# Sort stage of a gated mixture-of-experts layer: one-hots of a slot's eight choices by one 16-bit compare

## The chip, the cores and the metric

The kernel runs on one NeuronCore of one Trainium2 chip. The metric is device time in microseconds (us) of one launch. The kernel before was run three times: 846.76 us is the median, 845.94 and 850.07 us the lowest and the highest. The rows further down come from one more execution of it, under the hardware profiler, which took 846.99 us.

## The reference

The reference does two things with 2048 tokens of 512 numbers. First, a gated network with four experts chosen by the token's number (its weights are the context, 512 x 512 for each expert). Then a mixture of 32 small experts (512 to 192 to 512), of which each token uses the eight with the highest scores:

```python
x = x + jnp.tanh(g_xattn[0]) * _L0_xattn_ref(_layernorm(x, axis=-1), itok, ctx, ctx, ctx)
x = x + jnp.tanh(g_ffn[0]) * _L0_ffn_ref(_layernorm(x, axis=-1), wg, w1, v1, w2)
...
scores = jax.nn.softmax(x @ wg.T, axis=-1)
weights, idx = jax.lax.top_k(scores, K)
flat_e = idx.reshape(-1)
flat_t = jnp.repeat(jnp.arange(T), K)
order = jnp.argsort(flat_e)
t_s = flat_t[order]
xs = x[t_s]
```

The change is in what stands for `argsort` and `x[t_s]`: the making of the list that says which token is computed at which place of which expert's tiles.

## The kernel before

The program is written engine by engine, with semaphores set by hand; each engine's instructions run in the order in which they stand there. There are four stages.

1. Sorting the tokens by the four experts of the first network, and turning the context into bf16 pairs (`CT`).
2. The first network in 19 slots (`XT`) of 128 tokens (`x_rounds`), with the scores, the eight best and the gates of the second.
3. The sort stage. `mm` marks for each of the 128 partitions, 19 slots and 32 experts whether a token was chosen. VectorE works out for each slot and each of its eight choices (`K`) the place that the token gets in the sorted list: `m_pos`, split by `halves` into the tile's number `m_col` (0 to 163, `ML` is 164) and the row in the tile `m_lo` (0 to 127). The list itself, 128 rows by 164 tiles, is made by TensorE: for each slot and choice one matmul of a one-hot of the row (128 x 128, stationary) with a one-hot of the tile that carries the token's number (128 x 164, moving), 152 in all, added up in `pu[0]` (`place`, line 747). VectorE writes the tile one-hots by a compare with `iota_h` and a product with `x_list` (`onehots`, line 1114). ScalarE writes the other side, not as one-hots, but as a sign function of row minus place (`steps`, line 600), so that the sums come out as steps; one more matmul with `halfdiff` (line 758) takes the differences and so the list.
4. The second network, 148 tiles here (`m_rounds`): GpSimd gathers the rows of each tile by the list (line 454), three engines compute, GpSimd adds the results to the output by indirect DMA (line 467).

The slots of the sort stage are taken in this order on every engine: seven written out (`slots_before`), then groups of four in a loop. VectorE runs one group, 11 slots so far, then the tables that steer stage 4 (`tile_tables`, `tile_words`, lines 1079 to 1108), then the last two groups, 8 slots. Inside `tile_tables` it waits for a small matmul (line 753), which TensorE has in its order after the first 11 slots. The buffers `loh` and `colh` are a ring of four slots (`SORT_RING`), laid over `CT`: a slot's one-hots may be written when TensorE has used those of four slots before (`s_hotused`).

After the last matmul, VectorE copies the sums (line 1124), TensorE takes the differences, VectorE copies the list (line 1126), puts a spare row's number where no token stands (`unfilled`, lines 931 and 932), and hands the first four columns to GpSimd (line 1128), whose first gather starts stage 4.

At the start of the kernel, VectorE makes `halfdiff` out of `edge` and the identity, in four vector instructions and one more (lines 885 to 887, 920 and 921), the last two of them just before it copies the list of stage 2 (line 925).

Of the kernel before, what the change touches and what calls it, by code (L numbers as in the profile page):

```python
# [22 lines left out]
ACT = mybir.ActivationFunctionType  # L23
AX = mybir.AxisListType.X

P = 128
# [7 lines left out]
XT = T // P + XE - 1  # L34
# [3 lines left out]
ML = MT + 4  # L38
# [38 lines left out]
def at_least(eng, sem, value):  # L77

    if not (isinstance(value, int) and value <= 0):
        eng.wait_ge(sem, value)  # L80


def program(nc, x, itok, ctx4, g_x, g_f, wg, w1, v1, w2, out):
# [4 lines left out]
    with ExitStack() as ctx:  # L88
        def sb(name, shape, dt=F32):
            return ctx.enter_context(nc.sbuf_tensor(name, shape, dt))  # L90

        def sem(names):
            got = [ctx.enter_context(nc.semaphore(n)) for n in names.split()]
            return got if len(got) > 1 else got[0]
# [14 lines left out]
        halfdiff = sb("halfdiff", [P, P])  # L109
        edge = sb("edge", [P, 2, P])  # L110
# [75 lines left out]
        m_col = sb("m_col", [P, XT * K])  # L186
        m_lo = sb("m_lo", [P, XT * K])

        where = CT[:, :, :, :, :].rearrange("p e h k d -> p (e h k d)").bitcast(FP16)
        loh = where[:, 0:SORT_RING * K * P].rearrange("p (k n) -> p k n", n=P)  # L190
        colh = where[:, SORT_RING * K * P:SORT_RING * K * (P + ML)].rearrange("p (k n) -> p k n", n=ML)
# [10 lines left out]
        m_sums = sb("m_sums", [P, ML])  # L202
        m_list = sb("m_list", [P, ML])
# [58 lines left out]
        s_mlo, s_hotlo, s_hot, s_hotused, s_mlist, s_mdiff, s_mready, s_eready = sem("mplaces steps_low onehots_high onehots_used mlist mdifference mlist_ready experts_ready")  # L262
# [40 lines left out]
        def slots_before(step):  # L303
            for t in range(SORT_PEEL):
                step(At(None, t))

        def slot_groups(eng, step, first, last):
            with eng.Fori(first, last) as i:
                for c in range(SORT_PEEL, SORT_PEEL + SORT_RING):
                    step(At(i, c, SORT_RING))  # L310
# [178 lines left out]
        def _(act):  # L489
# [105 lines left out]
            def steps(sl):  # L595


                at_least(act, s_hotused, sl.plus(1 - SORT_RING).n * K)
                for k in range(K):
                    act.activation(loh[:, sl.mod(SORT_RING) * K + k], iota_h[:, 0:P], ACT.Sign, scale=-1.0,  # L600
                                   bias=m_lo[:, dyn(sl.n * K + k, 1)]).then_inc(s_hotlo, 1)

            act.wait_ge(s_mlo, 1)
            slots_before(steps)
            slot_groups(act, steps, 0, SORT_GROUPS)
# [7 lines left out]
        def _(pe):  # L613
# [128 lines left out]
            def place(sl, first=False, last=False):  # L742
                for k in range(K):
                    pe.wait_ge(s_hot, sl.n * K + (k + 1))
                    pe.wait_ge(s_hotlo, sl.n * K + (k + 1))
                    r = sl.mod(SORT_RING) * K + k
                    pe.matmul(pu[0][:, 0:ML], loh[:, r], colh[:, r], start=first and k == 0,
                              stop=last and k == K - 1).then_inc(s_hotused, 1)
# [8 lines left out]
            pe.wait_ge(s_mlist, 1)  # L757
            pe.matmul(pu[1][:, 0:ML], halfdiff[:, :], m_sums[:, :], start=True, stop=True).then_inc(s_mdiff, 1)
# [66 lines left out]
        def _(dve):  # L825
# [58 lines left out]
            for n, shift in ((0, 1.0), (1, 1.0 - P)):  # L884
                ins = dve.tensor_scalar(edge[:, n], iota_f[:, 0:P], shift, part_f[:, 0:1], ALU.add, ALU.is_equal)
            alone(s, ins)
            alone(s, dve.tensor_tensor(edge[:, 1], edge[:, 1], edge[:, 0], ALU.subtract))
# [9 lines left out]
            def halves(s, pos, posi, col, lo):  # L897

                alone(s, dve.tensor_copy(posi[:, 0], pos))
                dve.tensor_single_scalar(posi[:, 1], posi[:, 0], 7, ALU.logical_shift_right)  # L900
                alone(s, dve.tensor_single_scalar(posi[:, 2], posi[:, 0], P - 1, ALU.bitwise_and))
                dve.tensor_copy(col, posi[:, 1])
                alone(s, dve.tensor_copy(lo, posi[:, 2]))
# [16 lines left out]
            alone(s, dve.tensor_tensor(edge[:, 1], edge[:, 1], id_f[:, :], ALU.add))  # L920
            alone(s, dve.tensor_scalar(halfdiff[:, :], edge[:, 1], 0.5, None, ALU.mult))
# [129 lines left out]
            dve.tensor_scalar(m_lo[:, :], m_lo[:, :], 0.5, None, ALU.add).then_inc(s_mlo, 1)  # L1051
# [58 lines left out]
            def onehots(sl):  # L1110

                at_least(dve, s_hotused, sl.plus(1 - SORT_RING).n * K)
                for k in range(K):
                    dve.tensor_scalar(colh[:, sl.mod(SORT_RING) * K + k], iota_h[:, 0:ML], m_col[:, dyn(sl.n * K + k, 1)],
                                      x_list[:, dyn(sl.n, 1)], ALU.is_equal, ALU.mult).then_inc(s_hot, 1)

            slots_before(onehots)
# [6 lines left out]
            dve.tensor_copy(m_sums[:, :], pu[0][:, 0:ML]).then_inc(s_mlist, 1)  # L1124
            dve.wait_ge(s_mdiff, 1)
            alone(s, dve.tensor_copy(m_list[:, :], pu[1][:, 0:ML]))
            alone(s, unfilled(s, m_list, m_fix, m_row[:, 0:ML], ML))
# [84 lines left out]
```

## Time and profile before

| what | value |
|---|---|
| median of three runs | 846.76 us (845.94 to 850.07) |
| the profiled execution | 846.99 us, of which the trace's span is 845.2 us |
| busy in the span: TensorE, VectorE, ScalarE, GpSimd | 747.0, 573.9, 441.5, 527.0 us |
| chain of waits: share of TensorE | 50% |
| the sort stage's one-hots, first to last hand-over (lines 600 to 1128) | 197.3 to 249.7 us |
| matmuls, compares and step patterns of the stage | 152 each |

The span is what the profiler saw of the program; some 1.8 us of the execution lie outside it. Busy time is the union of an engine's instructions, and a matmul counts as busy until its result has been written, so a busy TensorE is not one that streams all the time. The stage that the change touches is a twentieth of the span.

### The profile page before, as it was taken

What the parts mean: (1) busy time and instruction counts of PE and PEld (TensorE: products, weight loads), DVE (VectorE), ACT (ScalarE), POOL (GpSimd) and SP (SyncE); (2) the same over time, 40 slices, a digit from 0 to 9 for tenths busy, and PEclk for the clock granted to TensorE, in tenths of its full rate; (3) what the DMA queues carried; (4) which work ended last, traced back from release to release, by engine and by line L of the source; (5) the groups of instructions that cost most, each with busy time, mean ns of one, the idle gap of its engine ahead of it and who ended that gap; (6) DMA issues with size and microseconds to landing.
All of it is one profiled execution on the core that took longest, in us unless ns stands there. A gap on an engine that the chain in (4) does not pass through costs nothing.

```text
span 845.2 us, 25125 instructions
## 1 busy us (share of the span) xinstructions
PE 747.0 (88%) x5315; PEld 462.2 (55%) x5409; DVE 573.9 (68%) x2049; ACT 441.5 (52%) x1116; POOL 527.0 (62%) x454
## 2 busy tenths in 40 slices
PE   5699999955677889999999999999999999999991
PEld 4456556542234555556665666656666656656650
DVE  8568888879885656676667566766667566666650
ACT  3567777746952444544455444544455455444430
POOL 1568888860013476667666676677677766767762
PEclk9899999975557999999999999999999999999996
DMA  6613322220007779989999999989999999898873
GB/s 214 201 63 103 115 102 98 107 102 14 1 12 214 166 160 230 220 201 223 232 225 208 248 217 210 208 200 246 225 210 220 235 233 209 199 247 163 152 146 50
DMA packets 84708, 144.37 MB, mean 171 GB/s; under 512 B 8864, under 2 KB 41632, under 8 KB 84672
## 3 DMA queue, kind: packets, MB, share of 16 engines
q0 software_dynamic: 38272, 97.20, 53.3%
q1 hardware_dynamic: 46400, 46.76, 17.4%
q8 instruction: 14, 0.23, 0.1%
q14 instruction: 22, 0.18, 0.1%
HBM read 94.32 MB, written 49.61 MB: 170 GB/s over the span
## 4 chain that ended last, share of the span: by engine, by line
PE 50%; issue 6%; DMA 4%; ACT 2%; DVE 1%; DVEq 1%; ACTq 1%; POOL 1%; POOLq 0%
PE bank L657 27%; PE bank L766 6%; PE bank L798 4%; DMA out_rows<-cstage,s_i 3%; PE bank L802 3%; PE bank L799 3%; PE bank L801 3%; PE bank L787 2%; PE bank L797 2%; ACT wsp L558 2%; DMA xg<-table,g_i 1%; POOL out_rows L467 1%; DVEq L317 1%; DVE wsp L1135 0%; DVE guT L1158 0%
## 5 line engine op out<-in xcount | busy, mean ns | idle before, releaser
L467 POOL DMA_INDIRECT out_rows<-cstage,s_i x148 | 240.1, 1622 | 137.5 <-ACT s_i L566 54.5
L657 PE MATMUL bank<-wsp,xT 128*128 x1776 | 315.1, 328 | 6.3 <-issue 5.5
L657 PEld LDWEIGHTS bank<-wsp,xT 128*128 128x128 f16 x1776 | 168.4, 98 | 104.5 <-issue 9.7
L454 POOL DMA_INDIRECT xg<-table,g_i x152 | 152.2, 1002 | 116.3 <-DVE g_i L1128 59.4
L1169 DVE SCALAR_TENSOR_TENSOR th<-sil,gw,bank 128x192 f32<-128x192 f32 x148 | 61.2, 413 | 188.2 <-ACT sil L573 181.2
L573 ACT ACTIVATE sil<-bank 128x192 f32<-128x192 f32 x148 | 48.3, 326 | 164.0 <-PE bank L657 159.1
L578 ACT ACTIVATE guhl<-th 128x192 bf16<-128x192 f32 x148 | 53.6, 362 | 109.5 <-DVE th L1169 109.5
L1142 DVE COPY xT<-bank 128x1024 f16<-128x1024 f16 x150 | 102.5, 684 | 9.8 <-PE bank L766 9.8
L565 ACT ACTIVATE cstage<-bank 128x512 f32<-128x512 f32 x148 | 87.1, 589 | 33.5 <-PE bank L802 33.5
L766 PE MATMUL bank<-id_h,xg 128*128 128x128 f16 x1200 | 92.6, 221 | 13.4 <-DMA xg<-table,g_i 13.4
L1135 DVE TENSOR_TENSOR wsp<-wst,wsp (+1 forms) x160 | 99.1, 684 | 0.1
L766 PEld LDWEIGHTS bank<-id_h,xg 128*128 128x128 f16 x1200 | 80.1, 99 | 34.2 <-DMA xg<-table,g_i 8.9
L558 ACT ACTIVATE wsp<-wst (+1 forms) x160 | 92.5, 618 | 1.0
L798 PE MATMUL bank<-wsp,guT 128*128 x148 | 56.3, 381 | 6.2 <-DVE guT L1158 1.8
L657 PE MATMUL bank<-CT,xT 128*128 x220 | 52.9, 388 | 4.1 <-ACT xT L526 3.7
L787 PEld LDWEIGHTS bank<-id_b,guhl 128*128 128x128 bf16 x444 | 37.3, 98 | 35.0 <-DVE guhl L1174 0.3
L1158 DVE COPY guT<-bank 128x384 bf16<-128x384 bf16 x148 | 51.8, 350 | 6.8 <-PE bank L787 6.6
L799 PE MATMUL bank<-wsp,guT 128*128 x148 | 56.3, 381 | 0.0
L801 PE MATMUL bank<-wsp,guT 128*128 x148 | 56.3, 381 | 0.0
L802 PE MATMUL bank<-wsp,guT 128*128 x148 | 56.3, 381 | 0.0
L657 PE MATMUL bank<-CT,guT 128*128 x216 | 51.7, 379 | 2.3 <-ACT guT L518 1.7
L600 ACT ACTIVATE CT<-iota_h,m_lo 128x128 f16<-128x128 f16 x152 | 44.6, 385 | 10.7 <-DVE m_lo L1051 8.8
(228 smaller groups left out, 1051.7 us busy)
## 6 DMA issues: line engine op xcount, KB each, us to landing
wst<-in_L_ffn_w SPq DMA_DIRECT2D x32, 384.0 KB
wst<-in_L_ffn_v SPq DMA_DIRECT2D x32, 384.0 KB
wst<-in_L_ffn_w SPq DMA_DIRECT2D x32, 256.0 KB
wst<-in_L_ffn_w SPq DMA_DIRECT2D x64, 128.0 KB
cstage<-in_ctx SPq DMA_DIRECT2D x4, 1024.0 KB, 6.3
xg<-table,g_i POOLq DMA_INDIRECT x152
out_rows<-cstage,s_i POOLq DMA_INDIRECT x148
xg<-in_x,x_from POOLq DMA_INDIRECT x22, 3.8
```

Of the source, the lines that this page charges most:

```text
L454: pool.indirect_dma_start(hrow_w[:, r], None, table, bass.IndirectOffsetOnAxis(ap=g_i[:, r:r + 1], axis=0))\
L467: pool.indirect_dma_start(out, bass.IndirectOffsetOnAxis(ap=s_i[:, r:r + 1], axis=0), ysb[:, r], None, compute_op=ALU.add).then_inc(s_add[ ...
L558: act.activation(wsp[:, dyn(e % SLOTS, 1), 0, at], wst[:, dyn(e % 2, 1), at], ACT.Copy).then_inc(s_whi, 1)
L565: act.activation(ysb[:, t.mod(4)], py[t.mod(2)][:, :], ACT.Copy).then_inc(s_y, 1)
L657: mm_ = pe.matmul(dst, lhs[:, (part * KD + k) * P:(part * KD + k + 1) * P], weights(w, k), start=first and k == 0 and (part, w) == (0, 0), ...
L766: last = pe.transpose(tp[b][:, c * P:(c + 1) * P], hrow[:, t.mod(4), c * P:(c + 1) * P], id_h[:, :])
L798: pe.matmul(py[b][:, :], a, w2_(P, 1, 0), start=False, stop=False)
L799: pe.matmul(py[b][:, :], lo, w2_(P, 0, 0), start=False, stop=False)
L801: pe.matmul(py[b][:, :], c, w2_(P, 0, 1), start=False, stop=False)
L802: pe.matmul(py[b][:, :], c, w2_(P, 1, 1), start=False, stop=True).then_inc(s_md, 1)
L1135: dve.tensor_tensor(wsp[:, dyn(e % SLOTS, 1), 1, at], wst[:, dyn(e % 2, 1), at], wsp[:, dyn(e % SLOTS, 1), 0, at], ALU.subtract).then_inc( ...
L1142: dve.tensor_copy(hT[:, b], tp[b]).then_inc(s_hte, 1)
```

## The change

- `onehots` on VectorE now writes, for a slot, both sides, by two instructions: a compare of `grid` (each number repeated eight times, 16-bit) with the slot's eight `m_lo`, 128 x 8 = 1024 columns, and one with its eight `m_col`, 164 x 8 = 1312 columns. The eight choices lie side by side, innermost. `m_lo` and `m_col` are 16-bit.
- `ids` on ScalarE multiplies the row one-hots of a slot by the token numbers (1024 columns, into a second ring), in place of eight step patterns.
- ScalarE writes `grid` (1312 columns) ahead of that, when the first network is through.
- `place` on TensorE reads one choice of a slot by a step of eight elements, 16 bytes, in the stationary and in the moving operand.
- The matmul with `halfdiff`, the two copies around it and the instructions that made `halfdiff` are gone; `unfilled` reads the list from PSUM. The addition of 0.5 to `m_lo` is gone, and the shift in `halves` keeps the sign.

```diff
@@ -106,8 +106,6 @@
         id_h = sb("id_h", [P, P], FP16)
         id_b = sb("id_b", [P, P], BF16)
         before = sb("before", [P, P])
-        halfdiff = sb("halfdiff", [P, P])
-        edge = sb("edge", [P, 2, P])
         ones = sb("ones", [P, XT * E])
         power = sb("power", [P, 2])
         zero_row = sb("zero_row", [P, ROW // 2], U32)
@@ -183,12 +181,14 @@
         m_off = sb("m_off", [P, 2, E])
         m_pos = sb("m_pos", [P, XT, K])
         m_posi = sb("m_posi", [P, 3, XT * K], I32)
-        m_col = sb("m_col", [P, XT * K])
-        m_lo = sb("m_lo", [P, XT * K])
+        m_col = sb("m_col", [P, XT * K], FP16)
+        m_lo = sb("m_lo", [P, XT * K], FP16)
 
         where = CT[:, :, :, :, :].rearrange("p e h k d -> p (e h k d)").bitcast(FP16)
-        loh = where[:, 0:SORT_RING * K * P].rearrange("p (k n) -> p k n", n=P)
-        colh = where[:, SORT_RING * K * P:SORT_RING * K * (P + ML)].rearrange("p (k n) -> p k n", n=ML)
+        at_col, at_grid = 2 * SORT_RING * K * P, SORT_RING * K * (2 * P + ML)
+        loh = where[:, 0:at_col].rearrange("p (h t n k) -> p h t n k", h=2, n=P, k=K)
+        colh = where[:, at_col:at_grid].rearrange("p (t n k) -> p t n k", n=ML, k=K)
+        grid = where[:, at_grid:at_grid + ML * K].rearrange("p (n k) -> p n k", k=K)
         e_col = sb("e_col", [E, 4])
         e_coli = sb("e_coli", [E, 2, 2], I32)
         e_tiles = sb("e_tiles", [E, 2])
@@ -199,8 +199,6 @@
         e_over = sb("e_over", [E, 2])
         e_clash = sb("e_clash", [E, 1])
         e_hot = sb("e_hot", [E, ML])
-        m_sums = sb("m_sums", [P, ML])
-        m_list = sb("m_list", [P, ML])
         m_fix = sb("m_fix", [P, ML])
         m_row = sb("m_row", [P, ML + 2], I32)
         t_exp = sb("t_exp", [P, ML])
@@ -259,7 +257,7 @@
         s_ex, s_exm, s_rden, s_g, s_mm, s_sr = sem("exp_done expm rden_done gates_done mask_done row_stored")
         s_ms, s_mcnt, s_msum, s_ecol, s_ebase, s_ecmp, s_eid = sem("msort mcounts msums ecol ebase ecmp eid_done")
         s_ehot, s_eclash = sem("ehot eclash_done")
-        s_mlo, s_hotlo, s_hot, s_hotused, s_mlist, s_mdiff, s_mready, s_eready = sem("mplaces steps_low onehots_high onehots_used mlist mdifference mlist_ready experts_ready")
+        s_grid, s_hotlo, s_hotid, s_hot, s_hotused, s_mready, s_eready = sem("grid_done onehots_low onehots_of_ids onehots_high onehots_used mlist_ready experts_ready")
         s_win, s_whi, s_wlo = sem("weights_in weights_high weights_low")
         s_hrow = sem("hrows0 hrows1 hrows2 hrows3")
         s_gi, s_si = sem("gather_index scatter_index")
@@ -592,17 +590,20 @@
             for n in range(WPART):
                 split_high(0, n)
 
-            def steps(sl):
-
-
+            act.wait_ge(s_mm2, XT)
+            act.activation(grid[:, :, :], iota_h[:, 0:ML].rearrange("p (n a) -> p n a", a=1).to_broadcast([P, ML, K]),
+                           ACT.Copy).then_inc(s_grid, 1)
+
+            def ids(sl):
+
+                r = sl.mod(SORT_RING)
+                act.wait_ge(s_hotlo, sl.plus(1).n)
                 at_least(act, s_hotused, sl.plus(1 - SORT_RING).n * K)
-                for k in range(K):
-                    act.activation(loh[:, sl.mod(SORT_RING) * K + k], iota_h[:, 0:P], ACT.Sign, scale=-1.0,
-                                   bias=m_lo[:, dyn(sl.n * K + k, 1)]).then_inc(s_hotlo, 1)
-
-            act.wait_ge(s_mlo, 1)
-            slots_before(steps)
-            slot_groups(act, steps, 0, SORT_GROUPS)
+                act.activation(loh[:, 1, r].rearrange("p n k -> p (n k)"), loh[:, 0, r].rearrange("p n k -> p (n k)"), ACT.Copy,
+                               scale=x_list[:, dyn(sl.n, 1)]).then_inc(s_hotid, 1)
+
+            slots_before(ids)
+            slot_groups(act, ids, 0, SORT_GROUPS)
             act.wait_ge(s_eready, 1)
             end = m_rounds(act, m_step, t_words[:, 2])
             y_out(end.plus(-2))
@@ -740,11 +741,11 @@
 
 
             def place(sl, first=False, last=False):
+                pe.wait_ge(s_hot, sl.plus(1).n)
+                pe.wait_ge(s_hotid, sl.plus(1).n)
                 for k in range(K):
-                    pe.wait_ge(s_hot, sl.n * K + (k + 1))
-                    pe.wait_ge(s_hotlo, sl.n * K + (k + 1))
-                    r = sl.mod(SORT_RING) * K + k
-                    pe.matmul(pu[0][:, 0:ML], loh[:, r], colh[:, r], start=first and k == 0,
+                    r = sl.mod(SORT_RING)
+                    pe.matmul(pu[0][:, 0:ML], loh[:, 1, r, :, k], colh[:, r, :, k], start=first and k == 0,
                               stop=last and k == K - 1).then_inc(s_hotused, 1)
 
             slots_before(lambda sl: place(sl, first=sl.c == 0))
@@ -754,8 +755,6 @@
             slot_groups(pe, place, SORT_HALF, SORT_GROUPS - 1)
             for sl in range(XT - SORT_RING, XT):
                 place(At(None, sl), last=sl == XT - 1)
-            pe.wait_ge(s_mlist, 1)
-            pe.matmul(pu[1][:, 0:ML], halfdiff[:, :], m_sums[:, :], start=True, stop=True).then_inc(s_mdiff, 1)
 
 
             def transpose_h(t):
@@ -881,10 +880,6 @@
 
 
 
-            for n, shift in ((0, 1.0), (1, 1.0 - P)):
-                ins = dve.tensor_scalar(edge[:, n], iota_f[:, 0:P], shift, part_f[:, 0:1], ALU.add, ALU.is_equal)
-            alone(s, ins)
-            alone(s, dve.tensor_tensor(edge[:, 1], edge[:, 1], edge[:, 0], ALU.subtract))
             dve.wait_ge(s_xcnt, 1)
             dve.wait_ge(s_xsum, 1)
             offsets(s, pg[:, 0:XE], pg[:, XE:2 * XE], x_tot, x_toti, x_off, x_run[:, :, TP - 1], x_cnt, XE, 0)
@@ -897,7 +892,7 @@
             def halves(s, pos, posi, col, lo):
 
                 alone(s, dve.tensor_copy(posi[:, 0], pos))
-                dve.tensor_single_scalar(posi[:, 1], posi[:, 0], 7, ALU.logical_shift_right)
+                dve.tensor_single_scalar(posi[:, 1], posi[:, 0], 7, ALU.arith_shift_right)
                 alone(s, dve.tensor_single_scalar(posi[:, 2], posi[:, 0], P - 1, ALU.bitwise_and))
                 dve.tensor_copy(col, posi[:, 1])
                 alone(s, dve.tensor_copy(lo, posi[:, 2]))
@@ -917,8 +912,6 @@
             dve.tensor_copy(x_expi[:, :], x_exp[0:1, (XE - 1) % 2]).then_inc(s_xexp, 1)
 
 
-            alone(s, dve.tensor_tensor(edge[:, 1], edge[:, 1], id_f[:, :], ALU.add))
-            alone(s, dve.tensor_scalar(halfdiff[:, :], edge[:, 1], 0.5, None, ALU.mult))
 
 
             dve.wait_ge(s_xlist, 1)
@@ -1048,7 +1041,6 @@
             alone(s, dve.tensor_scalar(m_pos[:, :, :], m_pos[:, :, :], -1.0, None, ALU.add))
             halves(s, m_pos[:, :, :].rearrange("p s k -> p (s k)"), m_posi, m_col[:, :], m_lo[:, :])
 
-            dve.tensor_scalar(m_lo[:, :], m_lo[:, :], 0.5, None, ALU.add).then_inc(s_mlo, 1)
 
 
             alone(s, dve.tensor_scalar(e_coli[:, 0], pg[0:E, 2 * E:2 * E + 2], float(P - 1), None, ALU.add))
@@ -1109,11 +1101,14 @@
 
             def onehots(sl):
 
+                r = sl.mod(SORT_RING)
+                of_slot = lambda m, n: m[:, dyn(sl.n * K, K)].rearrange("p (a k) -> p a k", a=1).to_broadcast([P, n, K])
+                at_least(dve, s_hotid, sl.plus(1 - SORT_RING).n)
+                dve.tensor_tensor(loh[:, 0, r], grid[:, 0:P], of_slot(m_lo, P), ALU.is_equal).then_inc(s_hotlo, 1)
                 at_least(dve, s_hotused, sl.plus(1 - SORT_RING).n * K)
-                for k in range(K):
-                    dve.tensor_scalar(colh[:, sl.mod(SORT_RING) * K + k], iota_h[:, 0:ML], m_col[:, dyn(sl.n * K + k, 1)],
-                                      x_list[:, dyn(sl.n, 1)], ALU.is_equal, ALU.mult).then_inc(s_hot, 1)
-
+                dve.tensor_tensor(colh[:, r], grid[:, :], of_slot(m_col, ML), ALU.is_equal).then_inc(s_hot, 1)
+
+            dve.wait_ge(s_grid, 1)
             slots_before(onehots)
             slot_groups(dve, onehots, 0, SORT_HALF)
             tile_tables()
@@ -1121,10 +1116,7 @@
             slot_groups(dve, onehots, SORT_HALF, SORT_GROUPS)
             dve.wait_ge(s_hotused, XT * K)
 
-            dve.tensor_copy(m_sums[:, :], pu[0][:, 0:ML]).then_inc(s_mlist, 1)
-            dve.wait_ge(s_mdiff, 1)
-            alone(s, dve.tensor_copy(m_list[:, :], pu[1][:, 0:ML]))
-            alone(s, unfilled(s, m_list, m_fix, m_row[:, 0:ML], ML))
+            alone(s, unfilled(s, pu[0][:, 0:ML], m_fix, m_row[:, 0:ML], ML))
             dve.tensor_copy(g_i[:, :], m_row[:, 0:4]).then_inc(s_gi, 1)
             dve.sem_inc(s_mready, 1)
 
```

On VectorE, from the last instruction ahead of the one-hots to the first of the tables (CT is the ring's memory, bank a PSUM bank). Before:

```order
L1073 TENSOR_SCALAR e_hot<-iota_f,e_col,e_clash 32x164
L1114 TENSOR_SCALAR CT<-iota_h,m_col,x_list 128x164 x32
L1114 TENSOR_SCALAR CT<-iota_h,m_col,x_list 128x164 [waits onehots_used]
L1114 TENSOR_SCALAR CT<-iota_h,m_col,x_list 128x164 x7
```

And of the change:

```order
L1065 TENSOR_SCALAR e_hot<-iota_f,e_col,e_clash 32x164
L1107 TENSOR_TENSOR CT<-CT,m_lo 128x1024 [waits grid_done]
L1109 TENSOR_TENSOR CT<-CT,m_col 128x1312
...
L1107 TENSOR_TENSOR CT<-CT,m_lo 128x1024 [waits onehots_of_ids]
L1109 TENSOR_TENSOR CT<-CT,m_col 128x1312 [waits onehots_used]
```

Eight compares of a slot became two; each waits for the ring's slot of four before, the first for ScalarE and the second for TensorE.

On the same engine, from the end of the loop over the slots to the hand-over to GpSimd. Before:

```order
L308 REGISTER_ALU
L308 COMPARE_AND_BRANCH
L1124 COPY m_sums<-bank 128x164
L1126 COPY m_list<-bank 128x164
L931 TENSOR_SCALAR m_fix<-m_list,spare_row 128x164
L932 SCALAR_TENSOR_TENSOR m_row<-m_list,m_fix 128x164
L1128 COPY g_i<-m_row 128x4
```

And of the change:

```order
L306 REGISTER_ALU
L306 COMPARE_AND_BRANCH
L924 TENSOR_SCALAR m_fix<-bank,spare_row 128x164 [waits onehots_used]
L925 SCALAR_TENSOR_TENSOR m_row<-bank,m_fix 128x164 [waits msort]
L1120 COPY g_i<-m_row 128x4 [waits msort]
```

The two copies left, and with them the wait for TensorE's matmul between them.

On ScalarE, from the first expert's weights to the loop. Before:

```order
L558 ACTIVATE wsp<-wst 128x512 [waits weights_in] x5
L600 ACTIVATE CT<-iota_h,m_lo 128x128 [waits mplaces]
L600 ACTIVATE CT<-iota_h,m_lo 128x128 x31
L600 ACTIVATE CT<-iota_h,m_lo 128x128 [waits onehots_used]
L600 ACTIVATE CT<-iota_h,m_lo 128x128 x7
```

And of the change:

```order
L556 ACTIVATE wsp<-wst 128x512 [waits weights_in] x5
L594 ACTIVATE CT<-iota_h 128x1312 [waits mm2_done]
L602 ACTIVATE CT<-CT,x_list 128x1024 [waits onehots_low] x4
L602 ACTIVATE CT<-CT,x_list 128x1024 [waits onehots_used,onehots_low] x3
L306 UNCONDITIONAL_BRANCH
```

The step patterns needed nothing of VectorE but the places; the scaled one-hots each wait for VectorE's compare.

## Rows read from the trace of the kernel before

**Rows 1.** Windows: busy PE, PEld, DVE, ACT, POOL (instructions), granted clock, DMA share, GB/s

```profile
205.00:221.00 16.00, 16.00 (x63) 6.39 (x62) 16.00 (x70) 16.00 (x56) 0.00 (x0) 0.50 0.01 2
...
231.80:247.20 15.40, 15.01 (x64) 6.61 (x64) 14.99 (x65) 11.34 (x36) 0.00 (x0) 0.50 0.01 2
...
263.00:267.00 4.00, 4.00 (x39) 2.84 (x38) 3.40 (x11) 3.51 (x8) 0.98 (x1) 1.00 0.01 2
```

**Rows 2.** Groups by line, 197 to 250 us: busy us, mean ns | idle before

```profile
L600 ACT ACTIVATE CT<-iota_h,m_lo 128x128 f16<-128x128 f16 x152 | 44.6, 385 | 10.7 <-DVE m_lo L1051 8.8 <-PE bank L747 1.8
L747 PE MATMUL bank<-CT 128*128 128x164 f16 x152 | 37.4, 313 | 7.8 <-ACT CT L600 7.8
L1114 DVE TENSOR_SCALAR CT<-iota_h,m_col,x_list 128x164 f16<-128x164 f16 x152 | 35.6, 309 | 0.3 <-issue 0.3
```

**Rows 3.** Timeline, one-hots and tables: start, length of the run of instructions, what

```profile
200.46 4.73 DVE L1114 TENSOR_SCALAR CT<-iota_h,m_col,x_list 128x164 f16<-128x164 f16 x20
...
204.87 27.53 ACT L600 ACTIVATE CT<-iota_h,m_lo 128x128 f16<-128x128 f16 x94
204.89 16.17 DVE L1114 TENSOR_SCALAR CT<-iota_h,m_col,x_list 128x164 f16<-128x164 f16 x69
...
220.98 0.31 DVE L1079 TENSOR_SCALAR t_exp<-bank 128x164 f32<-128x164 f32 x1
...
223.45 0.90 PE L753 MATMUL bank<-e_hot,ones 32*128 32x164 f32 x2
224.39 0.37 DVE L1086 SCALAR_TENSOR_TENSOR t_waits<-iota_f,m_tot,bank 1x164 int32<-1x164 f32 x1 [2.63 <-PE bank L753]
...
231.75 15.02 DVE L1114 TENSOR_SCALAR CT<-iota_h,m_col,x_list 128x164 f16<-128x164 f16 x64 [0.26 <-issue]
```

**Rows 4.** Timeline, from the last matmul to the first gather

```profile
247.17 0.33 DVE L1124 COPY m_sums<-bank 128x164 f32<-128x164 f32 x1 [0.41 <-PE bank L747]
...
247.56 0.92 PE L758 MATMUL bank<-m_sums,halfdiff 128*128 128x164 f32 x2 [0.42 <-DVE m_sums L1124]
...
248.87 0.30 DVE L931 TENSOR_SCALAR m_fix<-m_list,spare_row 128x164 f32<-128x164 f32 x1
...
249.57 0.17 DVE L1128 COPY g_i<-m_row 128x4 int32<-128x4 int32 x1
...
250.67 1.20 POOL L454 DMA_INDIRECT xg<-table,g_i  x1 [59.39 <-DVE g_i L1128]
```

**Rows 5.** Groups by line on VectorE, whole span

```profile
L1142 DVE COPY xT<-bank 128x1024 f16<-128x1024 f16 x150 | 102.5, 684 | 9.8 <-PE bank L766 9.8
...
L1158 DVE COPY guT<-bank 128x384 bf16<-128x384 bf16 x148 | 51.8, 350 | 6.8 <-PE bank L787 6.6
...
L910 DVE TENSOR_TENSOR x_colh<-x_colh,own_id 128x368 f16<-128x368 f16 x1 | 0.5, 541 | 0.0
```

**Rows 6.** Groups by line on ScalarE, whole span

```profile
L565 ACT ACTIVATE cstage<-bank 128x512 f32<-128x512 f32 x148 | 87.1, 589 | 33.5 <-PE bank L802 33.5
...
L518 ACT ACTIVATE guT<-bank 128x1024 bf16<-128x1024 bf16 x19 | 19.3, 1018 | 0.4 <-PE bank L700 0.4
```

**Rows 7.** Timeline: the same eight transposes at either clock

```profile
254.38 1.01 PE L766 MATMUL bank<-id_h,xg 128*128 128x128 f16 x8 [5.91 <-DMA xg<-table,g_i]
...
265.38 0.61 PE L766 MATMUL bank<-id_h,xg 128*128 128x128 f16 x8
```

**Rows 8.** Groups by line on VectorE: two sums over 64 columns

```profile
L895 DVE TENSOR_REDUCE x_pos<-x_run 128x16 f32<-128x64 f32 x1 | 0.3, 257 | 0.0
...
L861 DVE TENSOR_REDUCE x_cnt<-xm 128x4 f32<-128x64 f32 x1 | 0.2, 219 | 0.0
```

**Rows 9.** Timeline of the kernel's start: halfdiff, the first list, TensorE's wait

```profile
13.92 0.27 DVE L920 TENSOR_TENSOR edge<-edge,id_f 128x128 f32<-128x128 f32 x1
...
14.48 0.18 DVE L925 COPY x_list<-bank 128x23 f32<-128x23 f32 x1
...
16.64 4.84 PE L629 MATMUL bank<-id_f,cstage 128*128 128x128 f32 x24 [1.93 <-DVE CT L941]
```

## Prediction

> **What bounds the kernel now.** I went from the page's totals to the windows, since the change lies in one stage of some 50 us, then to the groups by line and the timeline of that stage. The windows [rows 1] show ScalarE and VectorE without a gap from 205 to 221 us, and TensorE "busy" all the time at a granted clock of 0.50, which is the 1.2 GHz level. That TensorE is not full: one matmul of 164 columns lasts 313 ns [rows 2], but at a column a cycle it streams for 164 / 1.2 GHz = 137 ns. What sets the pace is seen in the runs of [rows 3]. ScalarE writes 94 step patterns in 27.53 us, 293 ns each, and VectorE, which would take less, is held to it by the ring. After the tables ScalarE is ahead, and VectorE writes its 64 in 15.02 us, 235 ns each. So the first 11 slots go at ScalarE's pace, and the last 8 at VectorE's. Then comes a chain with nothing beside it: copy, matmul with halfdiff, copy, two instructions, hand-over, first gather [rows 4]. GpSimd had waited 59.39 us for it. Everything of the last 595 us starts from this hand-over, so I take a shift of it as a shift of the end, one for one.
>
> **Part one: VectorE's compares.** Eight instructions of 309 ns [rows 2] become two, over 1024 and 1312 columns. No row shows a two-operand instruction with all operands 16-bit. Two rows bound it. At the slow end stands line 910: 368 columns in 541 ns; its second operand, own_id, is 32-bit in the code. At the fast end stand the copies of lines 1142 and 1158, 16-bit on both sides: 1024 columns in 684 ns, 384 in 350 ns [rows 5]. Their slope is (684 - 350) / 640 = 0.52 ns a column over a fixed 150 ns; with the same fixed part line 910 comes to 1.06 ns a column. I take the fast end, because what sets line 910 apart, the 32-bit operand, is what the change removes. The Trainium skill, "VectorE: DVE Perf Modes", section "The perf-mode tier table", states that a tensor_tensor with all tensors 16-bit goes at two elements a cycle; no row here shows it, and the sum by the page would be the sum below. Consecutive instructions overlap: 309 - 235 = 74 ns of each is not paid. A slot then costs 684 + 835 - 2 x 74 = 1371 ns of VectorE; at the slow end 1235 + 1541 - 148 = 2628 ns. Before, a slot took 8 x 293 = 2344 or 8 x 235 = 1880 ns.
>
> **Part two: ScalarE.** One scaled copy of 1024 columns a slot. Line 600 takes 385 ns for 128 columns with a per-row operand [rows 2]; lines 565 and 518 give (1018 - 589) / 512 = 0.84 ns a column [rows 6]. So 385 + 896 x 0.84 = 1.14 us, less than VectorE's 1.37: hidden, but for the last slot of each half, where it is in the chain. The grid, 1312 columns, some 1.4 us, is written while VectorE still works out places (ScalarE idles 8.8 us before line 600 [rows 2]); it costs nothing.
>
> **Part three: TensorE.** Same 152 matmuls, but both operands are now read with a step of 16 bytes. No row of TensorE shows such a read, so both ends are worked out. Low end: no cost, 137 ns each, 1.10 us a slot, under VectorE's 1.37. From the nearest row of any engine: line 895 sums 64 columns at a step of 64 bytes in 257 ns, line 861 sums 64 adjacent ones in 219 ns [rows 8], 0.59 ns a column more, if all of it is the step; on TensorE 0.83 + 0.59 = 1.42 ns a column, 1.87 us a slot. High end: two cycles a column, 273 ns a matmul, 2.19 us a slot. I take the low end, for this reason: the same eight transposes take 1.01 us at clock 0.50 and 0.61 us at 1.00 [rows 7]; the read path can feed columns at nearly twice the rate that the slow clock asks for, and the sort stage runs at the slow clock. A step that halves the path's best rate would still keep up.
>
> **Part four: the two ends.** The add to m_lo leaves (0.15 + 152 x 0.52 ns - 0.07 = 0.16 us). The matmul with halfdiff and its copies leave: line 931 starts 1.70 us after line 1124 did [rows 4]. At the kernel's start, lines 920 and 921 leave, 0.56 us of VectorE up to line 925 [rows 9]; what follows there on VectorE holds TensorE's transposes (1.93 us of waiting), so some of it comes through, but transfers lie beside it: between 0 and 0.56, I take 0.3. The other edge instructions stand beside TensorE's counting matmuls: nothing.
>
> **The sum.** One-hots start at 200.46 - 0.16 = 200.30. Eleven slots: 11 x 1.371 + 0.07 = 15.15, so 215.45 (before, 220.98). The last row one-hots end 0.76 earlier, at 214.69; ScalarE has scaled them at 215.87; TensorE's eight matmuls issue in 1.10 and the small one takes 0.90 [rows 3], so line 1086 starts at 217.95 in place of 224.39. From there to the next compare it is 231.75 - 224.39 = 7.36 as before: 225.3. Eight slots, 11.04: 236.35. ScalarE's last is 1.18 behind the last row compare (235.6), 236.8; seven matmuls' streaming and a last one of 313 ns, 238.05. Then two instructions, 0.70 as before (249.57 - 248.87), and some 0.1 for reading PSUM and waking up: hand-over at 238.9 in place of 249.57. That is 10.7 us, with the kernel's start 11.0. The profiled execution took 846.99, so **836.0 us**; it stood 0.2 us above the median, which I leave aside. Its own range is 834 to 838: 833.5 if the denser matmuls also raise the clock (eight matmuls then end 0.5 us sooner at each of the two waits), 838 if most of the overlap of the 38 compares is lost (38 x 0.05).
>
> **Rivals.**
> - *TensorE becomes the bound, and the time rises.* With s us a slot on TensorE above 1.37, VectorE waits for the ring and the hand-over comes at: first start 202.2, plus 11 s, plus 1.1 to line 1086, plus 7.36, plus 1.9 until slot 12 is scaled, plus 8 s, plus 0.9, that is 213.4 + 19 s. It equals 249.57 (with 0.3 from the start) at s = 1.92, 1.46 ns a column: from there on the change loses. At two cycles, s = 2.19: 255.0, 5.4 later, less 0.3: **852 us**. For it: each of 8 choices is one element in 16 bytes, so nothing next to it is of use. Against it: the idle half of the read path at the slow clock. By a rule of the Trainium skill, "Advanced Engine Details and Errata", section "SBUF Cachelines", at least two hits on a 16-byte line are needed for full speed, and a new line with each access pays; that would be this rival; the only stepped read among the rows, line 895, agrees in sign.
> - *The penalty is that of VectorE's row*, s = 1.87 or less: between 836 and 847 us, most of the gain eaten.
> - *The 16-bit compare is not faster*, that is, the change does not do what it says: 2.628 us a slot. Eleven end at 229.3, line 1086 at 231.4, the restart is at 238.7, eight end at 259.8, the hand-over is at 261.9: 12.3 later, less 0.3: **859 us**. For it: the only two-operand row with 16-bit data [rows 5]; against it: its 32-bit operand.
>
> **How the numbers follow.** Forecast 0.45; VectorE-sized penalty 0.18; TensorE bound at or above break-even 0.25, of which 0.07 is beyond 856 us; slow compare 0.12. Range 833 to 856: it leaves out the slow compare and that 0.07, 0.19 in all. Half a per cent, 4.2 us, is about what a measurement of this kernel can tell from no change. Faster than 842.5: the forecast and not quite half of the second case, 0.52. Within: the rest of that and 0.09 of the third, 0.19. Slower: 0.29.
>
> **What would show it.** Line 1107 near 0.68 and line 1109 near 0.84 us; ScalarE's line 602 near 1.14 us; VectorE without idle time in the slots; the last 64 matmuls spread over some 11 us in groups of eight, each group within about 1.3 us; 2.0 to 2.6 us from the last compare to the hand-over. The prediction is wrong if VectorE waits for onehots_used, if matmuls of a group start more than 0.17 us apart, if a compare takes over 1.2 us, or if stage 4 is longer than before.

## The result, and the profile after

| | before | the change |
|---|---|---|
| median | 847.6 us (4 runs, the three above and one more, 845.94 to 850.07) | 855.76 us (4 runs, 855.29 to 857.14) |
| ratio, 95% interval | | 1.0098 (1.0074 to 1.0123) |
| the profiled execution, its span | 846.99, 845.2 us | 855.29, 853.3 us |
| first one-hot to hand-over | 200.46 to 249.57 us | 198.75 to 257.37 us |

The kernel became slower by about one per cent, 8 us. The forecast was 836.0, faster; the rival in which TensorE becomes the bound is what happened. The groups by line of the changed kernel, 185 to 265 us, show first what did come out as forecast and then what did not:

```profile
L748 PE MATMUL bank<-CT 128*128 128x164 f16 x152 | 45.4, 477 | 10.8 <-ACT CT L602 10.8
L748 PEld LDWEIGHTS bank<-CT 128*128 128x128 f16 x152 | 22.0, 146 | 33.8 <-issue 13.7 <-DVE CT L1109 11.7
L602 ACT ACTIVATE CT<-CT,x_list 128x1024 f16<-128x1024 f16 x19 | 21.9, 1150 | 38.4 <-DVE CT L1107 30.2 <-PE bank L748 8.2
L1109 DVE TENSOR_TENSOR CT<-CT,m_col 128x1312 f16<-128x1312 f16 x19 | 15.9, 835 | 6.0 <-PE bank L748 6.0
L1107 DVE TENSOR_TENSOR CT<-CT,m_lo 128x1024 f16<-128x1024 f16 x19 | 13.0, 682 | 0.2 <-issue 0.2
...
L594 ACT ACTIVATE CT<-iota_h 128x1312 f16<-128x1312 f16 x1 | 1.3, 1280 | 0.0
```

The compares take 682 and 835 ns, 29 us in all, where the one-hots before took 35.6 us on VectorE and 44.6 on ScalarE [rows 2]. But the mean matmul went from 313 ns [rows 2] to 477 ns, and both of the other engines now wait for it: "<-PE bank L748" stands behind 6.0 us of VectorE and 8.2 us of ScalarE. The timeline of the stage (start, length, what) shows the pace. It is put together from two views that meet at 215 us, so the first 88 matmuls, one run of 26.31 us, stand in it in two parts that overlap by one:

```profile
198.75 0.67 DVE L1107 TENSOR_TENSOR CT<-CT,m_lo 128x1024 f16<-128x1024 f16 x1
199.35 0.82 DVE L1109 TENSOR_TENSOR CT<-CT,m_col 128x1312 f16<-128x1312 f16 x1
...
200.75 14.46 PE L748 MATMUL bank<-CT 128*128 128x164 f16 x48 [1.24 <-ACT CT L602]
...
212.85 0.84 DVE L1109 TENSOR_TENSOR CT<-CT,m_col 128x1312 f16<-128x1312 f16 x1 [0.93 <-PE bank L748]
...
214.73 12.33 PE L748 MATMUL bank<-CT 128*128 128x164 f16 x41
...
227.94 0.37 DVE L1078 SCALAR_TENSOR_TENSOR t_waits<-iota_f,m_tot,bank 1x164 int32<-1x164 f32 x1 [8.78 <-PE bank L754]
...
235.22 0.69 DVE L1107 TENSOR_TENSOR CT<-CT,m_lo 128x1024 f16<-128x1024 f16 x1 [0.20 <-issue]
...
237.41 19.13 PE L748 MATMUL bank<-CT 128*128 128x164 f16 x64 [9.51 <-ACT CT L602]
256.58 0.39 DVE L924 TENSOR_SCALAR m_fix<-bank,spare_row 128x164 f32<-128x164 f32 x1 [8.55 <-PE bank L748]
...
257.37 0.17 DVE L1120 COPY g_i<-m_row 128x4 int32<-128x4 int32 x1
...
258.46 1.21 POOL L452 DMA_INDIRECT xg<-table,g_i  x1 [68.73 <-DVE g_i L1120]
```

The last 64 matmuls run without a break for 19.13 us. With 477 ns for the last one, a matmul starts every (19.13 - 0.477) / 63 = 0.296 us: 1.81 ns a column, 2.37 us a slot, against VectorE's 1.36. VectorE is done early and waits 8.78 and 8.55 us at the two places where it needs the sums; before, the first of these waits was 2.63 [rows 3] and the second 0.41 [rows 4]. The granted clock (the column behind POOL's) was 0.50 in both halves, the 1.2 GHz level, as before [rows 1]:

```profile
200.70:227.00 26.30, 26.25 (x89) 12.77 (x89) 14.07 (x24) 11.51 (x10) 0.00 (x0) 0.50 0.00 1
237.40:256.60 19.20, 19.13 (x64) 9.22 (x64) 8.94 (x14) 9.33 (x8) 0.00 (x0) 0.50 0.00 0
```

Piece by piece against [rows 3, 4]: the one-hots start 1.71 us earlier; from there to the wait behind the first 11 slots it is 29.19 us in place of 23.93, +5.26; the tables, 7.28 for 7.36; the second part 22.15 for 17.82, +4.33. Together +7.8 at the hand-over; the span grew by 8.1.

### The profile page after: what moved, and what is told of

It reads as the page before. It is cut to its first block, busy times and chain, and to the rows that moved or that the text cites. A ratio compares the mean times of both kernels' runs of the same rounds, so it can differ in the third digit from the quotient of the medians.

```text
span 853.3 us, 24625 instructions
## 1 busy us (share of the span) xinstructions
PE 751.1 (88%) x5313; PEld 466.4 (55%) x5407; DVE 563.8 (66%) x1927; ACT 418.9 (49%) x984; POOL 527.3 (62%) x454
## 4 chain that ended last, share of the span: by engine, by line
PE 51%; issue 6%; DMA 4%; ACT 2%; DVE 1%; DVEq 1%; ACTq 1%; POOL 0%; POOLq 0%
PE bank L658 27%; PE bank L765 6%; PE bank L797 4%; DMA out_rows<-cstage,s_i 3%; PE bank L800 3%; PE bank L798 3%; PE bank L801 3%; PE bank L786 2%; PE bank L796 2%; ACT wsp L556 2%; DMA xg<-table,g_i 1%; DVEq L315 0%; POOL out_rows L465 0%; DVE wsp L1127 0%; ACTq L315 0%
## 5 line engine op out<-in xcount | busy, mean ns | idle before, releaser
L748 PE MATMUL bank<-CT 128*128 128x164 f16 x152 | 45.4, 477 | 10.8 <-ACT CT L602 10.8
```

## The experiments

The theory at this point: a 16-byte step makes the TensorE read slow, and all else of the change works. Two ways for it to be so had to be told apart: the step costs TensorE cycles (1.81 ns are some two of them at this clock), or it costs a fixed time for each piece of memory touched. Also open was which operand pays, and whether the other engines, which use the same memory, are part of it.

The first four kernels keep the change and lay out the eight choices of a slot in another way. `GL` choices lie side by side in the row one-hots and `GC` in the tile one-hots, so that the stationary operand is read with a step of `GL` numbers and the moving one with a step of `GC` (2 bytes each). The work of VectorE and ScalarE has the same number of columns. These are the main lines of the edit for 2 and 2, against the change (`each` repeats the pattern of numbers for each group of choices):

```diff
+GL, GC = 2, 2
-loh = ....rearrange("p (h t n k) -> p h t n k", h=2, n=P, k=K)
+loh = ....rearrange("p (h t c n g) -> p h t c n g", h=2, c=K // GL, n=P, g=GL)
...
-pe.matmul(pu[0][:, 0:ML], loh[:, 1, r, :, k], colh[:, r, :, k], ...
+pe.matmul(pu[0][:, 0:ML], loh[:, 1, r, k // GL, :, k % GL], colh[:, r, k // GC, :, k % GC], ...
...
-dve.tensor_tensor(loh[:, 0, r], grid[:, 0:P], of_slot(m_lo, P), ALU.is_equal)
+dve.tensor_tensor(loh[:, 0, r], each(grid_l, P, GL), of_slot(m_lo, P, GL), ALU.is_equal)
```

### A step of 4 bytes

> The eight choices of a slot lie in four pairs, so TensorE reads both operands with a step of 4 bytes instead of 16; the vector compares keep their columns and their 16-bit pairs. Theory (the step of the moving operand makes a matmul start every 0.30 us in place of 0.14): groups of eight start at most 0.15 us apart, VectorE's two compares set the pace at 1.37 us a slot, the hand-over to GpSimd is near 237.5 us, the time 834 to 838 us. Rival A (the stationary operand's step sets it): the same here. Rival B (not the step: waits between the engines, the ring, or engines reading the same memory at the same time): matmuls still 0.30 us apart, 855 us.

Measured in four runs: 835.19 us (834.78 to 836.73) against 848.15 (seven runs, 846.09 to 849.79) of the kernel before on that chip, a ratio of 0.9861 (0.9843 to 0.9878). Its groups by line, its timeline at the end of the stage, and a window of it:

```profile
L751 PE MATMUL bank<-CT 128*128 128x164 f16 x152 | 18.8, 282 | 17.1 <-ACT CT L605 16.4
...
L1113 DVE TENSOR_TENSOR CT<-CT,m_col 128x1312 f16<-128x1312 f16 x19 | 15.7, 828 | 0.0
...
L1111 DVE TENSOR_TENSOR CT<-CT,m_lo 128x1024 f16<-128x1024 f16 x19 | 12.9, 679 | 0.2 <-issue 0.2
```

```profile
235.18 0.75 PE L751 MATMUL bank<-CT 128*128 128x164 f16 x8 [0.60 <-ACT CT L605]
...
235.97 0.39 DVE L927 TENSOR_SCALAR m_fix<-bank,spare_row 128x164 f32<-128x164 f32 x1 [1.53 <-PE bank L751]
...
236.76 0.17 DVE L1124 COPY g_i<-m_row 128x4 int32<-128x4 int32 x1
```

```profile
207.00:212.00 5.00, 2.85 (x32) 2.30 (x32) 5.00 (x9) 4.01 (x5) 0.00 (x0) 1.00 0.00 0
```

The compares cost the same (679 and 828 ns), VectorE has no idle time left (5.00 of 5.00 us in the window), and TensorE waits for each slot: its matmuls come in groups of eight that last 0.75 us. So the step was what cost the time; which operand's, and by what way, the next runs tell. (The clock was 1.00 in this window, but that is not needed for the gain: at 0.50 such a matmul takes 0.133 us, as the run with the price by itself shows below, 1.06 us a slot and still under VectorE's 1.36.) Of the 13.0 us, 10.7 are the stage itself (38.37 us from the first one-hot, at 198.39, to the hand-over; 49.11 before), and 2.07 an earlier start of the stage, to which the last section returns.

### A step of 8 bytes

```diff
-GL, GC = 2, 2
+GL, GC = 4, 4
```

> Two groups of four choices, a step of 8 bytes in both operands. If the cost comes only where no two elements share a 16-byte line: matmuls 0.14 to 0.15 us apart as with 4 bytes, 834 to 838 us. If it grows with the step: 0.2 to 0.24 us apart, 1.6 to 1.9 us a slot, 840 to 847 us. Rival B: 0.30 us, 855 us.

Measured, one run (848.15 us is the kernel before on this chip, for the next two runs too): 837.35 us, hand-over at 239.68, first one-hot at 200.63. The timeline:

```profile
227.20 0.68 DVE L1111 TENSOR_TENSOR CT<-CT,m_lo 128x1024 f16<-128x1024 f16 x1
...
228.01 1.04 PEld L751 LDWEIGHTS bank<-CT 128*128 128x128 f16 x8 [9.89 <-DVE CT L1113]
228.04 10.82 PE L751 MATMUL bank<-CT 128*128 128x164 f16 x64 [9.51 <-ACT CT L605]
...
228.56 0.68 DVE L1111 TENSOR_TENSOR CT<-CT,m_lo 128x1024 f16<-128x1024 f16 x1
...
229.35 1.03 PEld L751 LDWEIGHTS bank<-CT 128*128 128x128 f16 x8 [0.31 <-issue]
```

This view can mislead. The 64 matmuls stand in one run of 10.82 us, which would be 0.167 us each. But the weight loads show groups of eight, 1.34 us apart, each followed by a pause: the pace of VectorE's compares, 1.36 us apart. The modelled ends of the matmuls bridge the pauses. Seven slots of 1.355 and a last group of seven times 0.146 us (the price that is measured below) and 0.326 make 10.83. TensorE still has room at 8 bytes, and the stage took 39.05 us.

### The step in one operand alone

The moving operand with 16 bytes, the stationary one with 4:

```diff
-GL, GC = 2, 2
+GL, GC = 2, 8
```

> Stationary operand at a step of 4 bytes, moving operand at 16 bytes as in the change. Theory: matmuls 0.30 us apart, matmul duration 0.477 us, 855 us. Rival A: 0.14 to 0.15 us apart, 836 us.

Measured, one run: 855.6 us, hand-over at 257.70. The groups and the timeline:

```profile
L753 PE MATMUL bank<-CT 128*128 128x164 f16 x152 | 44.7, 471 | 10.7 <-ACT CT L607 10.7
```

```profile
238.04 18.84 PE L753 MATMUL bank<-CT 128*128 128x164 f16 x64 [9.51 <-ACT CT L607]
```

(18.84 - 0.471) / 63 = 0.292 us a matmul: nearly the whole loss is here. The stage took 57.85 us, from the first one-hot at 199.85, against 58.62 with both steps and 49.11 before. The other way round:

```diff
-GL, GC = 2, 2
+GL, GC = 8, 2
```

> Stationary operand at a step of 16 bytes, moving operand at 4 bytes. Theory: matmuls 0.14 to 0.15 us apart, weight loads at 0.146 us hidden behind them, 836 us. Rival A: 0.30 us apart, 855 us.

Measured, one run: 834.0 us, hand-over at 237.16. The groups:

```profile
L753 PE MATMUL bank<-CT 128*128 128x164 f16 x152 | 18.6, 277 | 16.9 <-ACT CT L607 16.6
L753 PEld LDWEIGHTS bank<-CT 128*128 128x128 f16 x152 | 15.2, 152 | 20.7 <-DVE CT L1115 18.3 <-issue 2.5
```

A weight load takes 152 ns here, against 115 with 4 bytes in both operands; but it takes 141 ns in the run without any step below, so that the step lengthens it is not shown. It lies beside the matmuls of the group, of which eight last 0.82 us. The stationary operand's step costs nothing that the end sees.

### The price by itself

To the kernel with 2 and 2, matmuls of the same size were added that read `x_loh`, idle by then, and write a bank that nobody reads: eight of each step ahead of the sort stage, and 24 of each behind the last tile, where the other engines have little left to do. This work is added to the kernel, so its total says nothing.

```diff
+every = lambda step, n: flat_x[:, 0:n * step].rearrange("p (n s) -> p n s", s=step)[:, :, 0]
+for _ in range(24):
+    pe.matmul(pu[1][:, 0:ML], every(1, P), every(2, ML), start=True, stop=True)
+for _ in range(24):
+    pe.matmul(pu[1][:, 0:ML], every(1, P), every(4, ML), start=True, stop=True)
...
```

> The kernel with a step of 4 bytes, and added to it matmuls with 164 moving columns whose result nobody uses: eight each with the moving operand at a step of 16, 24, 8, 4 and 2 bytes in TensorE's idle time ahead of the sort stage (granted clock 0.50), and 24 each at 2, 4, 8, 16, 24 and again 2 bytes after the last tile (clock 1.00 at first), then 24 each with the stationary operand at 16 and 24 bytes and a dense moving one. Theory (a moving read takes a fixed time for each 16-byte line, 1.8 to 2 ns, whatever the clock): at the slow clock 0.30, 0.30 or more, 0.17, 0.137, 0.137 us apart; at the full clock 0.07, 0.07 to 0.08, 0.17, 0.30 and 0.30 or more. Rival (the price is in TensorE's cycles): the full clock halves each of them, 0.15 us apart at 16 bytes and 0.08 at 8. Rival B (other engines read the memory at the same time): with the other engines idle after the last tile the 16-byte step costs nothing, 0.07. Stationary operand at 16 bytes: 0.085 us apart at the full clock.

Its timeline, TensorE alone. Lines 743 to 751 have a moving step of 16, 24, 8, 4 and 2 bytes; lines 841 to 847 of 4, 8, 16 and 24 bytes; line 851 has 16 bytes in the stationary operand alone:

```profile
188.23 2.49 PE L743 MATMUL bank<-x_loh 128*128 128x164 f16 x8
190.54 2.49 PE L745 MATMUL bank<-x_loh 128*128 128x164 f16 x8
192.86 1.35 PE L747 MATMUL bank<-x_loh 128*128 128x164 f16 x8
194.03 1.27 PE L749 MATMUL bank<-x_loh 128*128 128x164 f16 x8
195.10 1.26 PE L751 MATMUL bank<-x_loh 128*128 128x164 f16 x8
...
815.90 1.92 PE L841 MATMUL bank<-x_loh 128*128 128x164 f16 x24
817.66 3.68 PE L843 MATMUL bank<-x_loh 128*128 128x164 f16 x24
821.16 7.17 PE L845 MATMUL bank<-x_loh 128*128 128x164 f16 x24
828.15 7.11 PE L847 MATMUL bank<-x_loh 128*128 128x164 f16 x24
...
838.13 1.86 PE L851 MATMUL bank<-x_loh 128*128 128x164 f16 x24
```

The windows over them show the granted clock in the same column as above:

```profile
817.70:821.00 3.30, 3.30 (x25) 2.59 (x23) 0.00 (x0) 0.00 (x0) 0.59 (x1) 1.00 0.60 79
821.20:823.00 1.80, 1.80 (x8) 0.75 (x7) 0.00 (x0) 0.00 (x0) 0.91 (x1) 1.00 0.00 0
825.00:828.00 3.00, 3.00 (x12) 1.33 (x11) 0.00 (x0) 0.00 (x0) 0.00 (x0) 0.50 0.37 61
828.20:835.00 6.80, 6.80 (x25) 2.96 (x24) 0.00 (x0) 0.00 (x0) 0.00 (x0) 0.50 0.01 2
...
838.20:841.40 3.20, 3.20 (x49) 3.20 (x48) 0.00 (x0) 0.00 (x0) 0.00 (x0) 1.00 0.00 0
...
188.00:190.50 2.50, 2.50 (x10) 1.01 (x9) 1.79 (x9) 0.00 (x0) 0.96 (x1) 0.50 0.28 111
```

A run's length less the last matmul's own time (0.234 to 0.470 us), over the number of gaps, gives the time from one start to the next (the value for 2 bytes at 1.00 is that of line 839, 24 matmuls in 1.86 us from 814.20 on):

| moving step, bytes | us a matmul, clock 0.50 | us a matmul, clock 1.00 |
|---|---|---|
| 2 | 0.131 | 0.071 |
| 4 | 0.133 | 0.073 |
| 8 | 0.146 | 0.146 |
| 16 | 0.289 | 0.291 (began at 1.00, ended at 0.50) |
| 24 | 0.289 | |

The price at 8 bytes does not depend on the clock, nor does that at 16: the 24 matmuls of line 845 last 469 to 472 ns each although the clock halves under them. So it is a time and not a number of cycles. It doubles from 4 to 8 bytes at the fast clock and from 8 to 16, and is no larger at 24. That is what a fixed time for each 16 bytes of a partition would do: 164 columns touch 41, 82, 164 and 164 such pieces, and 0.073, 0.146, 0.291 and 0.289 us are 1.76 to 1.78 ns for each. The 4-byte value is no test of it, as 164 adjacent columns take 0.071 us at that clock; the other three are. In all of these rows a matmul takes about that or the time of adjacent columns, whichever is longer. No other engine is needed for it: ScalarE and VectorE do nothing in the windows from 817 us on, and in that of the 24-byte step, from 828.20 us on, GpSimd does nothing either and the DMA share is 0.01. The theory of cycles and that of contention both fall. Line 851, with 16 bytes in the stationary operand alone, takes 1.86 us for 24 matmuls, as line 839 does with none: that operand's step costs the matmuls nothing here.

The Trainium skill, "Advanced Engine Details and Errata", section "SBUF Cachelines", names lines of 16 bytes and says that it takes at least two hits on one for full speed. The runs agree on the 16 bytes. On two hits the measurement decides: at 8 bytes, two numbers to a line, a matmul takes 0.146 us at either clock, 11% over the dense one at the slow level and twice the 4-byte one at the fast level.

### All choices apart

If steps cost, why not have none? Each choice has its own adjacent one-hot, and each compare repeats one number along it:

```diff
-GL, GC = 2, 2
+GL, GC = 1, 1
```

> The same compares with each choice's one-hots dense (step 2 bytes): TensorE's step costs nothing, but the second operand of VectorE's compares now repeats one number innermost. If that takes VectorE back to one column a cycle: 1.24 and 1.54 us a compare, 2.63 us a slot, groups of eight matmuls with gaps between them, 855 to 859 us. If it keeps two columns a cycle: 0.68 and 0.84 us, as with pairs, 834 to 838 us.

Measured, one run: 855.57 us (844.3 for one run of the kernel before beside it), hand-over at 258.89. The groups:

```profile
L1113 DVE TENSOR_TENSOR CT<-CT,m_col 128x1312 f16<-128x1312 f16 x19 | 28.7, 1511 | 0.0
L751 PE MATMUL bank<-CT 128*128 128x164 f16 x152 | 24.2, 340 | 34.1 <-DVE CT L1113 34.1
L1111 DVE TENSOR_TENSOR CT<-CT,m_lo 128x1024 f16<-128x1024 f16 x19 | 23.0, 1211 | 0.2 <-issue 0.2
```

Now VectorE is the bound: 1511 ns where 828 were needed, a slot of 2.57 us, the matmuls in groups of eight with 1.3 us of waiting between them. The slope between the two compares is (1511 - 1211) / 288 = 1.04 ns a column, against (828 - 679) / 288 = 0.52 with two choices side by side. So in this kernel the choices have to lie at least two together for VectorE, and in TensorE's moving operand at most four together if it is to keep up with VectorE; the change's eight are too many for the one, and one is too few for the other.

## Why the prediction was wrong

The step that failed is the price of TensorE's stepped read, which the forecast put at nothing (part three): a matmul every 0.137 us was reckoned, and one every 0.296 was measured. That 855.76 lies at the upper end of the stated range says nothing for the forecast; the range reached that far for the sake of the rivals.

- **Part one, VectorE, held.** 682 and 835 ns against 684 and 835; successive compares overlap by 0.07 (198.75 to 199.35 for 0.67); with 4 and 8 bytes, where nothing holds VectorE up, a slot takes 1.355 us, against 1.371. The rival of a compare that is not faster did not happen here; the run with all choices apart shows that it was the layout, not the 16 bits alone, that kept it away. So the reason given for the fast end was not the whole one, and some luck was in the choice: line 910's second operand, `wide(own_id)` in the code, is not only 32-bit but also repeats one number 23 times innermost, and that pattern with all operands 16-bit has 1.04 ns a column, about line 910's 1.06. What a 32-bit operand alone would cost is not shown.
- **Part two, ScalarE, held.** 1150 ns against 1.14 us, the grid 1.28 against 1.4.
- **Part three, TensorE, failed**, at the sentence "A step that halves the path's best rate would still keep up". Its [rows 7] are transposes of adjacent numbers, eight to 16 bytes. They show how many columns a second the path can feed, and I read them as room for any access; a step of 16 bytes needs a new piece for each column, and by the price above, 1.77 ns a piece, the rate of pieces is what is limited. The path did not run at half its best rate (0.073 us at 4 bytes) but at a quarter. The high end was too low as well: two cycles, 273 ns, against 296 in the kernel and 289 to 291 alone, because the cost is no number of cycles. The nearest row, 1.42 ns a column from VectorE [rows 8], was closer to the measured 1.81 than the value I took.
- **Part four, the edges.** The end held: from the last matmul (237.41 + 19.13 = 256.54) to the hand-over it is 0.83 us, 0.8 said. The 0.56 us at the kernel's start are seen where the instructions left (the copy of the first list at 13.92 in place of 14.48 [rows 9]). The start of the one-hots, said 0.46 us earlier in all, came 1.71 us earlier; this is left open below.
- **The sum.** With the right s the rival's line is close: 213.4 + 19 x 2.37 = 258.4, less 1.45 because the first matmul started at 200.75 and not 202.2, is 257.0; the trace has 257.37. The terms added up for the kernel with 4 bytes too: its stage took 38.37 us, where the forecast had 238.9 - 200.3 = 38.6. The clock helped there: the last eight matmuls took 0.75 us at 1.00, where 1.27 had been reckoned at 0.50, so by an estimate from these numbers the rest came out some 0.3 us longer than added up. The forecast described a kernel in which the step costs nothing, and the change is not that kernel.
- **Of the four signs that I named, two appeared:** VectorE waits for onehots_used (6.0 us), and matmuls start 0.296 us apart. The other two did not: no compare takes over 1.2 us, and from the hand-over to the end of the span it is 595.9 us, against 595.6 before.

## What to carry to other kernels

Before several results are interleaved so that VectorE or ScalarE can write them in one instruction, work out how far apart TensorE's moving operand will then find its columns: here a step of 4 bytes was all but free at the slow level (0.133 us a matmul against 0.131) and one of 16 bytes more than doubled it (0.289). The layout has a middle: pairs of 16-bit numbers gave VectorE its fast compare and TensorE its fast read, and turned a loss of 8 us into a gain of 13, of which 10.7 lie in the stage and 2.1 in its earlier start, which is not explained. That an engine has time to spare at one access pattern need not hold for another: here rows of dense reads bounded dense reads only.

## What had not been expected

**The clock under stepped matmuls.** In the run with the price by itself, the granted clock fell from 1.00 (821.2 to 823.0 us) to 0.50 (825.0 to 828.0) while TensorE was busy without a gap with 16-byte steps; through the 8-byte ones before (817.7 to 821.0) it had stayed at 1.00. In the sort stage it stayed at 0.50 with the change, and was 1.00 with 4 bytes from 207 to 212 us, where TensorE was busy for 2.85 of 5.00 us; with 8 bytes it went from 0.50 (228 to 232 us) to 0.98 (232 to 239), TensorE being busy for 3.96 of 4.00 and 6.83 of 7.00 us. Busy time in the profile thus does not tell which way the clock goes; what does is not shown.

**The start of the sort stage.** The kernel with the change and those with another layout, whose code is nearly the same up to there, began their one-hots at 198.24 to 200.63 us. One row goes along with it, the clock at 32 to 34 us, in the first network: where it was 0.91 or 1.00, they began at 198.24 to 199.85, where it was 0.50, at 200.46 (the kernel before) and 200.63. The windows of the run with 4 bytes (stage at 198.39), then of that with 8 bytes (200.63):

```profile
32.00:34.00 2.00, 1.83 (x15) 0.94 (x13) 0.54 (x1) 0.58 (x2) 1.35 (x1) 1.00 1.04 334
```

```profile
32.00:34.00 2.00, 2.00 (x6) 0.73 (x5) 0.55 (x1) 0.00 (x0) 1.81 (x2) 0.50 1.05 355
```

The changed kernel (198.75) had 1.00 there as well. But this is one window among several, and that it is the cause is not shown: from 28 to 30 us it is the other way round, 0.50 with 4 bytes and 1.00 with 8. Whether the 0.56 us taken off the kernel's start have to do with it stays open; the comparison of the stages above does not depend on it.
